# TensorE's small and full-height products in alternating parts, the embedding at the head of an iteration, exponent bounds on VectorE

### Which function is being tuned?

```python
x = layernorm(h)                                        # h: (64, 37, 192), patches @ W + b + pos, class token first
dxprev = 0.5 * (left(x) + right(x)) - x
m = tanh((x + dxprev * maa_x) @ maa_w1).reshape(B, T, 5, 32)
mw, mk, mv, mr, mg = einsum('btcd,cde->cbte', m, maa_w2)     # "mix" products, 32 rows each
xw, xk, xv, xr, xg = [x + dxprev * (maa_n + mn) for each n]
r, k, v, g = xr @ Wr, xk @ Wk, xv @ Wv, silu(xg @ Wg)
w_h = -exp(heads(time_decay + tanh(xw @ decay_w1) @ decay_w2))
cs = cumsum(w_h)
A = tril(r e^clip(cs) . k e^-clip(cs)) + triu(r e^-clip(cs_b) . k e^clip(cs_b), 1)   # clip to -60..60
kn = k / max(norm(k), 1e-12)
P = eye(T) + exp(clip(softplus(temp) * kn @ kn.T, -20, 20))
y = A @ solve(P, v)                                     # 37x37 system for every image and head
h = h + (groupnorm(y) * g) @ Wo
h = h + gelu(layernorm(h) @ W0 + b0) @ W1 + b1
```

### Which lines change?

TensorE's functions are split into halves or more parts, and the program alternates parts of the solve's small products with parts of the chunk's full-height ones. The embedding stands in one run at the head of an iteration, ahead of the inverses. The mix products, the second decay product and the key norms read all 128 rows, the added ones zero (the mix weights become a zero-padded matrix per mix). The gram products move ahead of the last two backward-head products, and ScalarE's exponentials of them move ahead with them; the two backward-head copies move later on VectorE. The two clips to 60 and the exponent bounds (three passes and two clearings) move from GpSimd to VectorE, the bounds to the end of an iteration. The second phase keeps its order.

```diff
         chan_s = sb("chan_s", [HD, V_N])
         wtok_s = sb("wtok_s", [128, FK, D])
         w1_s = sb("w1_s", [128, 2, NMIX * MR])
-        w2a_s = sb("w2a_s", [128, D])
+        w2a_s = sb("w2a_s", [128, 4, D])
         w2b_s = sb("w2b_s", [MR, D])
         dw1_s = sb("dw1_s", [128, 2, DDEC])
-        dw2_s = sb("dw2_s", [DDEC, D])
+        dw2_s = sb("dw2_s", [128, D])
         wproj4_s = sb("wproj4_s", [128, 4, 2, D])
         ident_s = sb("ident_s", [128, 128])
         blocks_s = sb("blocks_s", [128, 2, HD])
@@ -176,13 +177,15 @@
         prod = sa("prod", [HD, 2, 2, TC])
         xs_k = sa("xs", [128, 2, 2, TC])
         xv_k = sa("xv", [128, 2, NB, TP])
-        dect = sa("dect", [DDEC, TC])
+        dect_k = sa("dect", [128, TC])
+        dect = dect_k[0:DDEC]
         ew = sa("ew", [HD, 2, NB, T + 1])
         csp = sa("csp", [HD, 2, NB, T + 1])
         cb = sa("cb", [HD, 2, TC])
         ex = sa("ex", [HD, 2, 2, TC])
         k_s = sa("k_s", [HD, 2, TC])
-        kn = sa("kn", [HD, 2, TC])
+        kn_k = sa("kn", [128, 2, TC])
+        kn = kn_k[0:HD]
         kns = sa("kns", [HD, 2, NB, TP])
         kpar = sa("kpar", [HD, 2, 2, TC])
         r_s = sa("r_s", [HD, 2, TC])
@@ -318,22 +321,21 @@
         for i in range(NC + 2):
             c1, c2, c3 = iteration(i)
             f = solve_of(i)
-            if c2 is not None:
-                ringa.add(("w1", c2), (m_ready, c2 + 1))
             if c1 is not None:
                 ringa.add(("embed", c1), (h_ready, c1 + 2))
             if c2 is not None:
-                ringa.add(("mix", c2, 0), (prod_ready, mix_count(c2, 0)))
+                ringa.add(("w1", c2), (m_ready, c2 + 1))
             if c3 is not None:
                 ringa.add(("kss", c3), (kmax_ready, c3 + 1))
             if c2 is not None:
+                ringa.add(("mix", c2, 0), (prod_ready, mix_count(c2, 0)))
                 ringa.add(("dec1", c2), (dect_ready, c2 + 1))
                 ringa.add(("mix", c2, 1), (prod_ready, mix_count(c2, 1)))
             if c1 is not None:
                 ringa.add(("mean", c1), (xc_ready, c1 + 1))
             if c2 is not None:
+                ringa.add(("mix", c2, 2), (prod_ready, mix_count(c2, 2)))
                 ringa.add(("k", c2), (k_ready, c2 + 1))
-                ringa.add(("mix", c2, 2), (prod_ready, mix_count(c2, 2)))
             if c1 is not None:
                 ringa.add(("var", c1), (rstd_log, c1 + 1))
             if c2 is not None:
@@ -366,14 +368,14 @@
             if f is not None:
                 add_s(f, 2)
             if c3 is not None:
-                add_heads(c3, "bwd", 1)
-                add_heads(c3, "bwd", 2)
+                for d in range(3):
+                    add_heads(c3, "gram", d)
             if f is not None:
                 add_y(f, 0)
                 add_y(f, 1)
             if c3 is not None:
-                for d in range(3):
-                    add_heads(c3, "gram", d)
+                add_heads(c3, "bwd", 1)
+                add_heads(c3, "bwd", 2)
         for i in range(NC + 2):
             d1, d2, d3 = c_iteration(i)
             f = c_solve(i)
...
+
+            def embed(c, part):
+                key = ("embed", c)
+                if part == 0:
+                    pe.wait_ge(pat_loaded, 16 * (c + 1))
+                    wait_free(pe, ringa, key)
+                o = apair(key)
+                half = part // 3
+                for f in range(2 * (part % 3), 2 * (part % 3) + 2):
+                    last = mm(o[0:HD, half, 0:PC], wtok_s[:, f, HD * half:HD * (half + 1)], pat[:, f, :],
+                              f == 0, f == FK - 1)
+                if part == 5:
+                    last.then_inc(ringa_made, 1)
...
-            def mix(c, n):
+                if part == 0:
+                    two_halves(o[:, 0, 0:TC], w1_s[:, :, 0:128], xxx_k)
+                else:
+                    two_halves(o[0:MR, 1, 0:TC], w1_s[:, :, 128:128 + MR], xxx_k).then_inc(ringa_made, 1)
+
+            def mix(c, n, half):
                 key, m = ("mix", c, n), MIXES[n]
-                if n == 0:
-                    pe.wait_ge(m_ready, c + 1)
-                wait_free(pe, ringa, key)
-                o = apair(key)
-                w2, mt, row = (w2a_s, m_a, MR * m) if m < 4 else (w2b_s, m_b, 0)
-                for half in range(2):
-                    last = mm(o[0:HD, half, 0:TC], w2[row:row + MR, HD * half:HD * (half + 1)],
-                              mt[row:row + MR, :], at_tile=(row, 0))
-                last.then_inc(ringa_made, 1)
-
...
+                if half == 0:
+                    if n == 0:
+                        pe.wait_ge(m_ready, c + 1)
+                    wait_free(pe, ringa, key)
+                w2, mt = (w2a_s[:, m, :], m_a) if m < 4 else (w2b_s, m_b)
+                last = mm(apair(key)[0:HD, half, 0:TC], w2[:, HD * half:HD * (half + 1)], mt[:, :])
+                if half == 1:
+                    last.then_inc(ringa_made, 1)
+
...
+            def decay_out(c, half):
+                key = ("dec2", c)
+                if half == 0:
+                    pe.wait_ge(dect_ready, c + 1)
+                    wait_free(pe, ringa, key)
+                last = mm(apair(key)[0:HD, half, 0:TC], dw2_s[:, HD * half:HD * (half + 1)], dect_k[:, :])
+                if half == 1:
+                    last.then_inc(ringa_made, 1)
+
...
-            def key_norms(c):
-                pe.wait_ge(k_ready, c + 1)
-                wait_free(pe, ringa, ("kss", c))
-                for half in range(2):
-                    last = mm(apair(("kss", c))[0:HD, half, 0:TC], blocks_s[0:HD, 1, :], kn[:, half, :])
-                last.then_inc(ringa_made, 1)
+            def key_norms(c, half):
+                key = ("kss", c)
+                if half == 0:
+                    pe.wait_ge(k_ready, c + 1)
+                    wait_free(pe, ringa, key)
+                last = mm(apair(key)[0:HD, half, 0:TC], blocks_s[:, 1, :], kn_k[:, half, :])
+                if half == 1:
+                    last.then_inc(ringa_made, 1)

...
-                for n in range(24 * part, 24 * (part + 1)):
+                for n in range(8 * part, 8 * (part + 1)):
                     col = N2 * (n % 24)
                     for row, count in slots_of(f):
                         last = mm(o[row:row + N2, n // 24, col:col + N2], gm_v[row:row + count, 0, :, n],
                                   gm_v[row:row + count, 1, :, n], at_tile=(row, row))
-                if part == 1:
+                if part == 5:
                     last.then_inc(ringh_made, 1)

@@ -760,69 +786,96 @@
             for i in range(NC + 2):
                 c1, c2, c3 = iteration(i)
                 f = solve_of(i)
-                if f is not None:
-                    inverse(f, 0)
-                if c2 is not None:
-                    lora_in(c2)
-                if f is not None:
-                    inverse(f, 1)
                 if c1 is not None:
-                    embed(c1)
-                    if c1 == 0:
-                        pe.wait_ge(w_loaded, 16 * NW)
-                if c2 is not None:
-                    mix(c2, 0)
-                if f is not None:
-                    first_products(f, 0)
-                if c3 is not None:
-                    key_norms(c3)
+                    for part in range(6):
+                        embed(c1, part)
+                if c1 == 0:
+                    pe.wait_ge(w_loaded, 16 * NW)
+                for part in range(2):
+                    if f is not None:
+                        inverse(f, 2 * part)
+                    if c2 is not None:
+                        lora_in(c2, part)
+                    if f is not None:
+                        inverse(f, 2 * part + 1)
+                for half in range(2):
+                    if f is not None:
+                        inverse(f, half + 4)
+                    if c3 is not None:
+                        key_norms(c3, half)
+                for half in range(2):
+                    if f is not None:
+                        first_products(f, 0, half, 4)
+                    if c2 is not None:
+                        mix(c2, 0, half)
+                if f is not None:
+                    first_products(f, 0, 2, 4)
+                    first_products(f, 0, 3, 4)
+                if c3 is not None:
                     heads(c3, "fwd", 0)
-                if f is not None:
-                    first_products(f, 1)
-                if c2 is not None:
-                    decay_in(c2)
-                    mix(c2, 1)
+                for half in range(2):
+                    if f is not None:
+                        first_products(f, 1, half, 2)
+                    if c2 is not None:
+                        decay_in(c2, half)
+                if c2 is not None:
+                    mix(c2, 1, 0)
+                    mix(c2, 1, 1)
                 if c3 is not None:
                     heads(c3, "fwd", 1)
```

(214 more changed lines are left out.)

59 lines of the change are left out of this document (22 added, 37 removed).

### What does the profiler show before the change?

How to read it: one execution, slowest core, us unless ns; L and a number is a source line. 1 busy time by engine, 2 the same in 40 slices (tenths; PEclk the granted TensorE clock), 3 DMA queues, 4 the chain that set the end, 5 groups by cost and what they waited for, 6 DMA issues and landing times.

```text
span 1040.8 us, 31474 instructions
## 1 busy us (share of the span) xinstructions
PE 804.1 (77%) x14002; PEld 575.1 (55%) x14002; DVE 613.6 (59%) x1683; ACT 345.7 (33%) x625; POOL 154.9 (15%) x99
## 2 busy tenths in 40 slices
PE   4769766798698588589958957638747889989888
PEld 2335434466466356456636746536625667667666
DVE  7354488667668637954765785672772566662210
ACT  1244525244235222502343252231232231334322
POOL 6010401301301300130230032030000000000000
PEclk9779868667668566765665575565556698899989
DMA  5101201001011010200010040030110021111100
GB/s 154 43 10 44 88 35 45 16 31 45 1 45 46 3 45 2 90 11 3 23 68 3 3 142 4 2 107 3 54 37 12 3 80 37 45 42 33 44 9 17
DMA packets 13870, 39.75 MB, mean 38 GB/s; under 512 B 2261, under 2 KB 5599, under 8 KB 13736
## 3 DMA queue, kind: packets, MB, share of 16 engines
q1 hardware_dynamic: 13736, 37.75, 11.2%
HBM read 23.20 MB, written 14.55 MB: 36 GB/s over the span
## 4 chain that ended last, share of the span: by engine, by line
PE 67%; DVE 18%; issue 8%; ACT 6%; POOL 1%; DVEq 0%; ACTq 0%; POOLq 0%
PE bank L543 38%; PE bank L544 28%; DVE suo L1577 2%; DVE suo L1585 2%; DVE gm L1612 2%; DVE prod L1463 1%; ACT L1278 1%; DVE din_m L1629 1%; ACT kpar L1040 1%; DVE suo L1605 1%; DVE rdiag L1570 1%; DVE xxx L1451 1%; DVE xpad L1436 1%; DVE wv L1631 1%; DVE xv L1484 1%
## 5 line engine op out<-in xcount | busy, mean ns | idle before, releaser
L1577 DVE SCALAR_TENSOR_TENSOR suo<-suo,rdiag 128x342 f32<-128x342 f32 (+5 forms) x360 | 136.9, 421 | 0.4
L544 PE MATMUL bank<-gm 19*19 19x19 f32 (+1 forms) x3072 | 48.2, 205 | 101.3 <-DVE gm L1612 70.4
L1585 DVE TENSOR_TENSOR suo<-suo 128x342 f32<-128x342 f32 (+5 forms) x360 | 107.8, 340 | 0.0
L544 PEld LDWEIGHTS bank<-gm 19*19 19x19 f32 (+1 forms) x3072 | 45.4, 134 | 108.8 <-DVE gm L1612 73.0
L544 PE MATMUL bank<-tx,av 18*19 18x53 f32 x1536 | 78.1, 270 | 21.0 <-ACT tat L1133 17.8
L543 PE MATMUL bank<-xs,wproj_s 128*96 128x296 f32 x192 | 74.1, 546 | 6.1 <-DVE xs L1482 6.0
L544 PEld LDWEIGHTS bank<-tx,av 18*19 18x19 f32 x1536 | 60.0, 131 | 29.4 <-issue 29.2
L1463 DVE SCALAR_TENSOR_TENSOR prod<-bank,chan_s,dx 96x296 f32<-96x296 f32 x80 | 38.2, 517 | 61.2 <-PE bank L544 61.1
L1330 POOL TENSOR_SCALAR din_m<-din_m 32x864 f32<-32x864 f32 x16 | 49.4, 3088 | 142.3 <-ACT av L1098 141.6
L543 PE MATMUL bank<-pat,wtok_s 128*96 128x288 f32 x192 | 60.1, 480 | 11.1 <-DVE bank L1381 11.1
L544 PE MATMUL bank<-av,tx 18*32 18x35 f32 x1536 | 58.8, 239 | 9.5 <-issue 8.5
(11 more groups left out here) (179 smaller groups left out, 1485.9 us busy)
## 6 DMA issues: line engine op xcount, KB each, us to landing
at_spill<-at SPq DMA_DIRECT2D x8, 888.0 KB, 3.9
atc<-at_spill SPq DMA_DIRECT2D x8, 888.0 KB, 5.7
pat<-in_patches SPq DMA_DIRECT2D x8, 864.0 KB, 5.0
h_spill<-hbuf SPq DMA_DIRECT2D x8, 222.0 KB, 4.7
gate_spill<-th SPq DMA_DIRECT2D x8, 222.0 KB, 3.4
y_spill<-yT SPq DMA_DIRECT2D x8, 222.0 KB, 2.3
yin<-y_spill SPq DMA_DIRECT2D x8, 222.0 KB, 2.8
gin<-gate_spill SPq DMA_DIRECT2D x8, 222.0 KB, 3.1
```

Source lines behind the costliest of these rows:

```text
L544: return nc.tensor.matmul(o, l, r, start=start, stop=stop, tile_position=at_tile)
L1577: stt(out=o_m[:, l, 0:N2 * k].rearrange("p (c i) -> p c i", i=k), in0=s_m[:, l, N2 + k, 0:k].unsqueeze(1).broadcast_to([128, N2, k]), scal ...
L1585: tt(rest, rest, o_m[:, l, 0:N2 * k].rearrange("p (c i) -> p c i", i=k), ALU.subtract).then_inc(fstep, 1)
```

### How long did it take before?

| | before |
|---|---|
| median of 3 runs | 1040.07 us (1036.28 to 1047.69) |
| the profiled execution | 1042.62 us, span 1040.8 us |
| TensorE matmul busy | 804.1 us, 77% of the span |
| VectorE busy | 613.6 us, 59% |
| ScalarE busy | 345.7 us, 33% |
| GpSimd busy | 154.9 us, 15% |
| granted TensorE clock, mean | 0.716 |
| chain that ended last | PE 67%, DVE 18%, issue 8%, ACT 6%, POOL 1% |

### What was expected?

Two chains stalling at each iteration's head, TensorE for VectorE's factor and VectorE for GpSimd's bounds, were taken to set its length. Gains of 32 + 12 + 15 + 25 = 84 us, less overlap 80, gave 960 us (915 to 1005).

### Did it help?

The edit cost 4.5% of the run time.

| | before | after |
|---|---|---|
| median | 1038.17 us (1033.78 to 1047.69) | 1086.02 us (1081.74 to 1089.52) |
| ratio, 95% interval | | 1.0446 (1.0361 to 1.0531) |
| span of the profiled execution | 1040.8 us | 1080.0 us |
| granted TensorE clock, mean | 0.716 | 0.730 |
| TensorE matmul busy | 804.1 us | 808.4 us |

What follows compares the result with a forecast made beforehand.

Steps and rivals of the forecast that it cites:

- 25 us of gain for the clock: TensorE's clock, raised in part by full-height products between small ones and no 10 us hole: 5 us on each of five iterations.
- the bounds as free of waiting: Bounds on VectorE: 3 to 3.5 us without a wait, since the grams are earlier, against 8.47 us of waiting for GpSimd.
- The embedding in the gap: Head of iterations 4 to 7: 8.74 us of embedding products fill TensorE's 10.70 us stop, about 8 us each, 32 us.
- 32 + 12 + 15: Forecast gains in us: embedding in TensorE's gap, embedding placed earlier in iterations 1 to 3, bounds moved to VectorE.
- The 12 us for the iterations ahead of the first inverse: Iterations 1 to 3, without inverse: embedding goes ahead of a product that waits for VectorE, some 12 us together.
- The bounds' 15 us: Bounds moved to VectorE end its wait for GpSimd: 4 to 5 us over eight iterations, partly overlapping, another 15 us.
- the 3 to 3.5 us estimated: Estimated VectorE cost of the bounds' three passes of 864 to 912 values, scaled from a 592-wide operation of 0.75 us.
- the 0.61: Granted TensorE clock at which the prediction read the key norms' products as taking 701 ns.
- the 406 ns: Time the prediction took for the embedding's products, against 701 ns for the key norms', in its clock term.
- The side that the prediction gave 0.05: Slower kernel, chance 0.05: broken-up products leave the clock below 0.6, the factor is delayed; 1065 us.

### Why was the prediction wrong?

The forecast was 960 us, 80 us faster; the kernel took 1086.02 us, 48 us slower. The main cause is the new order of TensorE's work, and in the last third of ScalarE's with it, which puts off results that VectorE and ScalarE wait for. Some 77 us lie between the changed kernel and one that has only the embedding at the head and the bounds on VectorE (1009.27 us). The two alternations in the middle of an iteration, of the key projection and of the second decay product with products of the solve, account for 32 of them (1053.93 us with these two full-height products put whole in front) and the new order of the last third for 30 (1056.19 us with only that put back). With both put back the kernel took 1021.2 us. By the ratios to the kernel before, measured beside each, these shares are 29, 27 and, for both together, 61 us. The last 12 us, up to 1009 (16 by the ratios), lie in what then still differs: the alternations earlier in an iteration, the products widened to 128 rows, and the key norms and the third mix in an earlier place. In the traces most of it lies in iterations 4 and 6 (82.5 against 76.7 us, 97.2 against 87.6). Its parts were not told apart. Nor were the two alternations of the middle, and halving a product was not tried apart from putting it behind.

1. **The step that failed: the alternation was taken as an alternation of clock levels alone.** The prediction set 25 us of gain for the clock and no cost for the order in which results come out; VectorE's waits for the mixes were to shrink from 61.1 us and grew to 97.4. An alternating pair ends its full-height product later than one in front and in one piece would. In iteration 7 the decay product's second half, put behind the second half of the solve's third second-stage product, ended at about 530 us. ScalarE made its exponentials at 530.12, and VectorE's scan waited 5.84 us for them; over the kernel this wait grew from 5.0 to 36.1 us. VectorE takes its instructions in order: the elimination step behind the scan had its operands at 525.20 us and started at 533.49. With the decay product and the key projection each in one piece ahead of the solve's product the wait was 7.2 us. The Trainium skill (PSUM — Partial Sum Buffer, section "Engine vs sequencer instructions") says that the queues of ScalarE, VectorE and GpSimd are strictly first in, first out, and that matmuls complete in program order. The trace agrees, by that elimination step.

2. **The last third was read as a gain only.** The grams come earlier there, and the prediction counted the bounds as free of waiting for that reason. They were: the bounds start without a wait. But the grams' exponentials and one more pass (`re`) moved ahead of the attention output on ScalarE, and the grams on TensorE. From the timeline of iteration 7 after the change:

```profile
542.89 0.74 PE L547 MATMUL bank<-kpar,kns 32*64 32x74 f32 x32
...
543.57 0.79 PE L547 MATMUL bank<-atc,pv 64*32 64x74 f32 x48
...
546.46 1.43 ACT L1118 ACTIVATE re<-ex,chan_s 96x592 f32<-96x592 f32 x2
546.80 0.76 PE L547 MATMUL bank<-atc,pv 64*32 64x74 f32 x48 [1.28 <-ACT av L1151]
547.78 0.69 ACT L1198 COPY yT<-bank 96x296 f32<-96x296 f32 x2
548.21 0.90 DVE L1695 COPY_PREDICATED yT<-odd_s,bank 96x296 f32<-96x296 uint32 x2 [4.82 <-ACT yT L1198]
```

   The first half of the output (`atc,pv`) was in its bank at about 544.4 us. The second half waited for ScalarE to clear a gram's bank, and ScalarE copied `yT` at 547.78, behind `re`. VectorE stood 4.82 us, with the rest of its factor behind it, so the factor came later, and TensorE's stop at the next head was as long as before (67.9 us in all, 70.4 before). With the last third as before it was 35.9 us. The embedding had filled the gap, and this order opened it again.

3. **The embedding in the gap was right in direction, and too large.** The embedding and the bounds together, alone on the kernel before, gained 30 us, where the prediction had 32 + 12 + 15 = 59. Iterations 4 to 7 gave 81.3 + 79.1 + 94.5 + 95.2 - (76.7 + 81.6 + 87.6 + 85.8) = 18.4 us, not 32; iteration 5 grew, and why was not traced. The 12 us for the iterations ahead of the first inverse seem to have come, since the first factor's transposes began at 174.0 us instead of 186.4, but that the number fits is luck. VectorE came to the start of that factor 7.1 us earlier, mostly by the embedding, which no longer stood between the first product of a chunk and its first mix; another 7.4 us came there from the bounds, for which it had waited 12.80 us; and 2.1 us were lost again up to the transposes.

4. **The bounds' 15 us were there in small part.** Three passes on VectorE took 0.60, 0.60 and 0.64 us, less than the 3 to 3.5 us estimated, and its wait of 8.47 us went. The first factor gained the 7.4 us just named. But in iteration 8, which has no embedding and so shows the bounds by themselves, nothing came of it: it took 82.1 us with embedding and bounds moved and 82.2 before; iteration 9, without embedding too, took 66.2 and 68.7. In iteration 8 VectorE began the next factor 2.2 instead of 8.5 us after the head, then waited 4.8 us for the first mix, where it had not waited before, and had the second mix at 32.0 instead of 32.2 us. Its waits for mixes rose from 61.1 to 85.3 us in all. A wait that is followed by another for the same chain was counted as time won.

5. **The clock gave nothing in the sum.** The mean granted clock was 0.716 before and 0.730 after; TensorE was busy 804.1 and 808.4 us, so its products as a whole ran no faster. Some did: the products for the layernorm's mean, put between parts of the solve, took 471 ns on average instead of 653. Others took longer: the key norms 706 instead of 653, the first four mixes 572 instead of 513, though the mixes took 564 in the kernel with only the embedding and the bounds moved, with 32 rows and no alternation. Whether the widening to 128 rows does anything to the clock was not tried by itself. The row that the term was read from does not carry it either: the 0.61 is the mean of a stretch from 480 to 520 us, while the key norms ran at 471 to 473 us, where the granted clock was 0.50, the lower of its two levels (1.2 of 2.4 GHz), and the 406 ns are the shortest of the embedding's products, whose median is 426.

The side that the prediction gave 0.05, broken-up products and a delayed factor, is what happened, but in the main by another way than it named: the clock was not below that of before, the order of results was at fault.

### What carries over to other kernels?

Where engines take their work in order and wait for each other several times in an iteration, cut no product in halves to mix it with another before asking who waits for each of the two: the one awaited first belongs whole in front. An idle gap is worth filling only if the work that ends the gap does not move back by as much; look at what releases the gap in the new order, not only at what fits in. A wait that goes away counts only up to the next wait on the same chain; an iteration that lacks the other parts of a change shows what one part is worth, and a sum that comes out right can be made of other parts than were forecast.

### What did the runs show of the hardware?

A bound of 32 x 864 values took 3.08 us on GpSimd and 0.60 us on VectorE, and the pass over 128 x 912 values 3.26 and 0.64 us. The clips of 96 x 592 and 96 x 608 values took 2.18 and 2.70 us on GpSimd and 0.45 and 0.46 us on VectorE, where a two-operand pass of 96 x 592 values took 0.76 us.
